# A beat-scheduled attention and mixture-of-experts kernel: x2's transposes share a PSUM bank with the first shift rows one beat later, experts start one beat later, the W1 load and the front stages move forward

## The chip, the cores and the metric

One core of one Trainium2 chip. The metric is the device time of one execution in microseconds (us). The kernel before takes 264.89 us, the median of 3 runs (264.34 to 266.52).

## The reference, cut to what matters

Input x and a context, each 8 batches x 256 tokens x 128 channels, float32. Sixteen heads of width 8, then 8 experts of hidden width 256, of which each token uses two.

```python
x = x + mha(layernorm(x), ctx, ctx)          # Q, K, V, softmax over 256 keys, output projection Wo
n = layernorm(x)
probs = softmax(n @ Wr + br)                  # 8 experts
cw = top-2 of probs, the rest zero
h = relu(n @ W1[e] + b1[e])                   # 128 -> 256, for every expert
x = x + sum_e cw[e] * (h @ W2[e] + b2[e])
```

## The kernel before

Everything is written out by hand, engine by engine, with semaphores. Each of the five engines runs one loop over **beats** t = 0 to 45 (`FIRST_BEAT` to `LAST_BEAT`). A batch n reaches a stage at beat 4n + (the stage's number), and the numbers stand in one table at the top (L32 to L35). Four beats make one batch, so most of the program is a repeating pattern of four beats. In this text **position 0, 1, 2, 3** is a beat's number modulo 4.

What a batch goes through, with its beats before the change:

- STATS (-10), NORM (-9), IN_T (-7), PROJECT (-6), STACK (-5): layer norm statistics on VectorE, the constants on GpSimd (`inverse_root`), the normalised `xn` on ScalarE, its transposes with the context's on TensorE, the projections to query, key and value (two matmuls `wq_grouped`, `wk_grouped` into PSUM tile `misc`, and V), then on ScalarE four passes `q_whole`, `k_whole`, `q_hi`, `k_hi` (`take_query_key`), on GpSimd `q_lo`, `k_lo`, and six DMAs of 128 KB that lay the parts out in `Qs` and `Ks` (`stack`). This text calls these the front stages. `later` restricts these numbers to batches 4 to 7 (`EARLY` = 4); batches 0 to 3 take them in the first beats.
- MAXIMA (0 to 3): TensorE computes the scores once, VectorE takes the row maxima (`negm`, L997). SHIFTS (2 and 4): the maxima of one half of the heads are split on GpSimd (`negm_parts`), transposed on TensorE into `misc`, copied by ScalarE (`take_shift`) and sent by a DMA into a row of `Qs`. SCORES (3 to 6): TensorE computes the shifted scores, ScalarE the exponentials (`probs`, L797). The first half of a batch's scores waits for the first shift rows (`shifts_in[0]`), the second half for the second.
- VALUES (4 to 7), HEADS (7), CONTEXT (8): probabilities times V, the transposes back, the division, the output projection, the residual and second layer norm (VectorE `residual`, GpSimd `inverse_root`, ScalarE `x2n`).
- X2_T and ROUTER (9): TensorE transposes `x2n` into `misc[:, 0:256]`, ScalarE copies it twice (`x2T`, `x2T_hi`), TensorE computes the router's logits, VectorE picks the best two (`top_two`, `rank`, `choose`, before the beat's gates), ScalarE `router_exp`, GpSimd `combine_weights` (eight small operations). COMBINED (10): the weights `cw` are transposed, stored to HBM and broadcast back over all partitions by SyncE's DMAs.
- HIDDEN (11 to 14) and DOWN (12 to 15): per beat four hidden tiles. A tile is three matmuls (L1324), a gate on VectorE (`g_t`, L1010), a split on ScalarE (`g_hi`, L773) and GpSimd (`g_lo`, L678), and one beat later three matmuls that sum up the output (L1337). BIAS2 (14) adds the bias, OUT (16) transposes and adds the result.

`late` and `experts` add one beat to HIDDEN, DOWN, BIAS2 and OUT of batches from `LATE` = 4 on:

```python
        if t == BEATS * n + beat + (n >= LATE):
            return Batch(n)
```

So beat 27 (after batch 3's last hidden tiles in beat 26) has no hidden tiles, and beat 28 has hidden tiles but no down matmuls.

Within a beat TensorE's queue holds: the first pair of score runs, the values, the small transposes into `misc`, the second pair of score runs (which waits for the exponentials of the first), the output projection or the router, the bias, four times (hidden, down), and at the end heads, input transposes or projections. Hidden tiles and maxima take three PSUM banks in turn (`TURNS`): hidden tile 3 waits for the gate of hidden tile 0 (`turn_taken`). `misc` is one bank; `take_bank` makes each use wait until the last use was read out. The uses of one call share the bank: the second shift rows lie beside the context's transposes, the first shift rows (`misc[:, 0:256]`) beside those of `cw` (`misc[:, 256:512]`).

The weights are prepared while the first beats run: SyncE loads W2 early and W1 in four pieces in beats 4 to 7 (`LOAD_W1`, each after a wait on the exponentials). `w1_in` is the tile `cw_b` of even batches, used as a landing place. ScalarE rounds two pieces per beat in beats 5 to 8 (`weights_high`, `w_hi`), GpSimd makes the rest in beats 6 to 9 (`weights_low`, `w_lo`), and in beat 7 (`FOLD_BIAS`) it adds the output bias to four batches of x (`add_bias`, L673). The shift rows of batches 0 and 1 are sent from ScalarE's DMA queue (`FIRST_SHIFTS` = 2), those of later batches from SyncE's.

## Time and profile before

| | |
|---|---|
| median of 3 runs | 264.89 us |
| the profiled execution | 266.29 us, of which the trace's span 264.5 us |
| TensorE busy | 233.3 us (88%) |
| VectorE, ScalarE, GpSimd busy | 191.0 us (72%), 181.8 us (69%), 158.9 us (60%) |
| mean granted TensorE clock | 0.973 of full speed |

Times in the profile are microseconds from the span's start. PE is TensorE's matmuls, PEld its weight loads, DVE VectorE, ACT ScalarE, POOL GpSimd, SP SyncE. A "q" behind an engine marks its DMA queue. Matmul ends are modelled, so a gap between the starts of two matmuls is surer than a busy time. In square brackets stands how long the engine sat idle before an instruction, and whose signal came last.

The beats can be found by their first score matmuls (L1383, L1389): beat 4 starts at 29.99, beat 9 at 53.89, beat 11 at 68.38, beat 12 at 74.18, beat 20 at 128.56, beat 24 at 155.73, beat 27 at 175.25, beat 28 at 179.45, beat 29 at 185.9.

### The profile page before, as it was taken

The page shows a single profiled execution, that of the slowest core. Times are in us where ns is not written, and L with a number is a line of the kernel's source. Part 1 is how long each engine was busy: PE and PEld are TensorE (multiplying, and loading weights), DVE is VectorE, ACT ScalarE, POOL GpSimd, SP SyncE. Part 2 cuts the span into 40 slices and gives each one's busy share as a digit, 9 for nine tenths or more (in the row PEclk, how much of TensorE's full clock was granted, in tenths as well). Part 3 has the DMA queues.
Part 4 walks back from the last instruction along what each step waited for, and adds up shares of the span by engine and source line. Part 5 has one row for each costly group of instructions (what it writes and reads, how often), then busy time and mean ns, then how long its engine had stood idle before and what let it go on. Part 6 is the DMA issues. An engine that isn't in the chain of part 4 may idle for free.

```text
span 264.5 us, 6241 instructions
## 1 busy us (share of the span) xinstructions
PE 233.3 (88%) x2188; PEld 181.6 (69%) x2188; DVE 191.0 (72%) x482; ACT 181.8 (69%) x453; POOL 158.9 (60%) x335
## 2 busy tenths in 40 slices
PE   6785886959889999999999999998999999988994
PEld 6663453536567777777777777776767767987993
DVE  7577567654687778777877687888787576786993
ACT  4377366775887879777967797685877687474651
POOL 6677505497367866776667666751776455365351
PEclk9999799895999999999999999999999999999999
DMA  5467117000350043113410441032005002000200
GB/s 176 139 203 228 49 48 227 11 5 20 129 195 5 20 180 128 45 21 133 158 38 1 93 175 62 0 87 103 0 5 160 6 21 74 11 0 25 79 22 20
DMA packets 15679, 20.49 MB, mean 77 GB/s; under 512 B 2640, under 2 KB 12832, under 8 KB 15520
## 3 DMA queue, kind: packets, MB, share of 16 engines
q1 hardware_dynamic: 14704, 19.63, 23.1%
q10 hardware_dynamic: 944, 0.46, 0.6%
q8 instruction: 18, 0.29, 0.5%
q14 instruction: 13, 0.11, 0.1%
HBM read 11.89 MB, written 1.11 MB: 49 GB/s over the span
## 4 chain that ended last, share of the span: by engine, by line
PE 51%; ACT 21%; DVE 12%; issue 6%; POOL 5%; DMA 4%; ACTq 1%; POOLq 0%
PE turn_bank L1324 11%; PE y_bank L1337 9%; PE s_bank L1383 8%; ACT probs L797 7%; PE o_bank L1358 6%; PE misc L1194 5%; DVE negm L997 4%; ACT g_hi L773 4%; DMA Qs<-shift_rows 3%; DVE g_t L1010 3%; ACT x2n L767 3%; PE y_bank L1309 2%; PE o_bank L1337 2%; PE turn_bank L1389 1%; DVE stats L987 1%
## 5 line engine op out<-in xcount | busy, mean ns | idle before, releaser
L997 DVE TENSOR_REDUCE negm<-turn_bank 128x2 f32<-128x512 f32 x128 | 82.5, 687 | 43.6 <-PE turn_bank L1389 43.3
L678 POOL TENSOR_TENSOR g_lo<-g_t,g_hi 128x256 fp32r<-128x256 f32 x104 | 74.5, 745 | 24.4 <-ACT g_hi L773 24.3
L797 ACT ACTIVATE probs<-s_bank 128x512 f32<-128x512 f32 x128 | 68.8, 589 | 12.5 <-PE s_bank L1383 11.2
L773 ACT ACTIVATE g_hi<-g_t 128x256 fp32r<-128x256 f32 x128 | 51.2, 416 | 34.5 <-DVE g_t L1010 33.8
L1010 DVE SCALAR_TENSOR_TENSOR g_t<-turn_bank,b_neg,cw_b 128x256 f32<-128x256 f32 x128 | 56.2, 477 | 9.8 <-PE turn_bank L1324 9.0
L1383 PE MATMUL s_bank<-Qs,Ks 32*128 32x256 f32 x256 | 35.0, 337 | 12.0 <-ACT probs L797 6.3
L1324 PE MATMUL turn_bank<-x2T_hi,w_hi 128*128 128x256 f32 x128 | 41.2, 322 | 4.1 <-DVE g_t L1010 3.6
L1383 PEld LDWEIGHTS s_bank<-Qs,Ks 32*128 32x128 f32 x256 | 21.1, 190 | 27.4 <-ACT probs L797 14.7
L1358 PE MATMUL o_bank<-probs,v_pad 128*32 128x256 f32 x512 | 36.3, 403 | 0.0
L1324 PE MATMUL turn_bank<-x2T_lo,w_hi 128*128 128x256 f32 x128 | 35.8, 279 | 0.0
L1324 PE MATMUL turn_bank<-x2T_hi,w_lo 128*128 128x256 f32 x128 | 35.8, 279 | 0.0
L1389 PE MATMUL turn_bank<-Ks,Qs 32*128 32x256 f32 x256 | 33.5, 325 | 1.2 <-DMA Qs<-q_hi 0.7
L1337 PE MATMUL y_bank<-g_hi,w_lo 128*128 128x256 f32 x112 | 31.8, 284 | 0.7 <-DVE g_lo L1072 0.7
L1337 PE MATMUL y_bank<-g_lo,w_hi 128*128 128x256 f32 x112 | 31.4, 280 | 0.0
L1337 PE MATMUL y_bank<-g_hi,w_hi 128*128 128x256 f32 x112 | 31.4, 280 | 0.0
L1324 PEld LDWEIGHTS turn_bank<-x2T_hi,w_hi 128*128 128x128 f32 x128 | 24.1, 188 | 9.5 <-DVE g_t L1010 6.0
L1324 PEld LDWEIGHTS turn_bank<-x2T_lo,w_hi 128*128 128x128 f32 x128 | 24.2, 189 | 0.0
L1324 PEld LDWEIGHTS turn_bank<-x2T_hi,w_lo 128*128 128x128 f32 x128 | 24.1, 188 | 0.0
L639 POOL CAST negm_parts<-negm 128x16 fp32r<-128x16 f32 x16 | 3.7, 231 | 31.8 <-DVE negm L997 31.8
L1389 PEld LDWEIGHTS turn_bank<-Ks,Qs 32*128 32x128 f32 x256 | 21.2, 190 | 2.2 <-DVE negm L997 1.0
L1337 PEld LDWEIGHTS y_bank<-g_hi,w_lo 128*128 128x128 f32 x112 | 21.0, 188 | 1.2 <-DVE g_lo L1072 0.9
L1358 PEld LDWEIGHTS o_bank<-probs,v_pad 128*32 128x32 f32 x512 | 13.8, 113 | 10.7 <-issue 1.6
(171 smaller groups left out, 420.0 us busy)
## 6 DMA issues: line engine op xcount, KB each, us to landing
cw_b<-cw_scratch SPq DMA_DIRECT2D x6, 768.0 KB, 5.7
cw_b<-cw_scratch SPq DMA_DIRECT2D x10, 256.0 KB, 3.9
Ks<-k_hi SPq DMA_DIRECT2D x16, 128.0 KB, 2.1
Qs<-q_hi SPq DMA_DIRECT2D x14, 128.0 KB, 2.2
x_all<-in_x_dram SPq DMA_DIRECT2D x8, 128.0 KB, 3.2
Ks<-k_lo SPq DMA_DIRECT2D x8, 128.0 KB, 2.1
Qs<-q_lo SPq DMA_DIRECT2D x8, 128.0 KB, 2.1
cw_b<-in_L_ffn_W_dram SPq DMA_DIRECT2D x1, 1024.0 KB
```

The source lines that it names most:

```text
L678: pool.tensor_tensor(g_lo[:, n % G_BUFS, :], g_t[:, n % G_BUFS, :], g_hi[:, n % G_BUFS, :].bitcast(F32), ALU.subtract).then_inc(g_lo_ready ...
L767: act.activation(dst[:, t, :], x_all[:, NT * b.n + t:NT * b.n + t + 1, :], ACT.Identity, bias=nmr[:, ln, t:t + 1], scale=rstd[:, ln, t:t + ...
L773: act.activation(g_hi[:, n % G_BUFS, :], g_t[:, n % G_BUFS, :], ACT.Copy).then_inc(g_hi_ready, 1)
L797: act.activation(probs[:, h % P_BUFS, :, :], s_bank[h % 2][:, :, :], ACT.Exp, scale=EXP_SCALE).then_inc(p_ready, 1)
L997: dve.tensor_reduce(negm[:, b.par, :, maxima_head(b, h)], scores_bank(b, h), AX.X, ALU.max, negate=True).then_inc(negm_ready, 1)
L1010: dve.scalar_tensor_tensor(g_t[:, n % G_BUFS, :], hidden_bank(b, n), b1_neg[:, n:n + 1], cw_b[:, b.par, e, :], op0=ALU.max, op1=ALU.mult)\
L1194: return pe.transpose(dst, src, ident[0:src.shape[0], 0:src.shape[0]])
L1324: last = pe.matmul(hidden_bank(b, n), w[:, n, :], xT[:, b.par, :], start=k == 0, stop=k == 2)
L1337: last = pe.matmul(y_of(b), w[:, n, :], g[:, n % G_BUFS, :], start=n == 0 and k == 0, stop=n == TILES - 1 and k == 2)
L1358: last = pe.matmul(o_bank[cols, g, :], padded[:, head // 2, 16 * j:16 * j + 32], probs[:, n % P_BUFS, k, :], start=j == 0 and k == 0, stop ...
L1383: last_s = pe.matmul(s_bank[j][:, t, :], Ks[s.buf][rows, quad, t * P:(t + 1) * P], Qs[s.buf][rows, quad, :], start=True, stop=True)
L1389: last_m = pe.matmul(scores_bank(m, k + j)[:, t, :], Qs[m.buf][rows, quad, t * P:(t + 1) * P], Ks[m.buf][rows, quad, :], start=True, stop= ...
```

## The change

It rewrites the table and follows it up:

- Front stages of batches 4 to 7: STATS -10 to -12, NORM -9 to -11, IN_T -7 to -10, PROJECT -6 to -8, STACK -5 to -7, the context's load -10 to -13. Input transposes now stand at position 2, projections at position 0, `take_query_key` and `xn` at position 1. The load of x for batch 4 moves into the small loads at the start.
- X2_T and ROUTER 9 to 10, COMBINED 10 to 11: the transposes of x2 are no longer alone in `misc`; they share it with the first shift rows, which move into `misc[:, 256:512]`. The last batch keeps its own beats (`ending`).
- HIDDEN, DOWN, BIAS2, OUT 11, 12, 14, 16 to 12, 13, 15, 17, with `LATE` = 8, which no batch reaches: batches 0 to 3 one beat later, batches 4 to 7 in the beats they had. The gap moves from beat 27 to beat 11.
- W1's four pieces are issued in one go behind the stacks of batches 1 and 2, with no wait, ahead of beat 0's loop.

```diff
-STATS, NORM, IN_T, PROJECT, STACK, LOAD_CTX, LOAD_X, ADD_BIAS = -10, -9, -7, -6, -5, -10, -13, -6
+STATS, NORM, IN_T, PROJECT, STACK, LOAD_CTX, LOAD_X, ADD_BIAS = -12, -11, -10, -8, -7, -13, -13, -6
 MAXIMA, SHIFTS, SCORES, VALUES = 0, (2, 4), 3, 4
-HEADS, CONTEXT, X2_T, ROUTER, COMBINED = 7, 8, 9, 9, 10
-HIDDEN, DOWN, BIAS2, OUT = 11, 12, 14, 16
+HEADS, CONTEXT, X2_T, ROUTER, COMBINED = 7, 8, 10, 10, 11
+HIDDEN, DOWN, BIAS2, OUT = 12, 13, 15, 17
...
-LATE = 4
+LATE = 8
...
+                load_x(Batch(EARLY), x_loaded)
...
             stack(Batch(2))
+            load_hidden()
             for t in beats:
...
-                if 0 <= t - LOAD_W1 < SPLITS:
-                    sp.wait_ge(p_ready, QUAD * (t - SCORES))
-                    load_hidden(t - LOAD_W1)
...
-                act.activation(shift_rows[:, half, :], misc[0:2 * HG, half * S:half * S + S], ACT.Copy).then_inc(shift_ready[half], 1)
+                act.activation(shift_rows[:, half, :], misc[0:2 * HG, S:2 * S], ACT.Copy).then_inc(shift_ready[half], 1)
...
             def x2_transposes(b):
-                take_bank(("x2T", b))
+                if b.n == LAST:
+                    take_bank(("x2T", b))
...
-                                                    ("cwT", before_last(t, COMBINED)), ("shift0", at(t, SHIFTS[0]))) if of]
+                                                    ("cwT", before_last(t, COMBINED)), ("shift0", at(t, SHIFTS[0])),
+                                                    ("x2T", before_last(t, X2_T))) if of]
```

How it moves instructions, at three places. First ScalarE's queue before the change, from a beat at position 3 (15) into position 0 (16). `q_whole` to `k_hi` are the query and key passes of a front stage, `xn` is the first layer norm, `yT` the experts' result:

```order
L797 ACTIVATE probs<-s_bank 128x512 x2
L879 ACTIVATE q_whole<-misc,bqk 128x256
L881 ACTIVATE k_whole<-misc,bqk 128x256
L887 ACTIVATE q_hi<-q_whole 128x256
L888 ACTIVATE k_hi<-k_whole 128x256
L773 ACTIVATE g_hi<-g_t 128x256 x4
L964 ACTIVATE yT<-y_bank 128x256
L767 ACTIVATE xn<-x_all,nmr,rstd 128x128 x2
L797 ACTIVATE probs<-s_bank 128x512 x2
L818 ACTIVATE ctxT<-misc 128x256
L777 ACTIVATE shift_rows<-misc 16x256
```

The same queue in the changed kernel, from a beat at position 1 (13) into position 2 (14):

```order
L878 ACTIVATE q_whole<-misc,bqk 128x256
L880 ACTIVATE k_whole<-misc,bqk 128x256
L886 ACTIVATE q_hi<-q_whole 128x256
L887 ACTIVATE k_hi<-k_whole 128x256
L772 ACTIVATE g_hi<-g_t 128x256 x4
L766 ACTIVATE xn<-x_all,nmr,rstd 128x128 x2
L796 ACTIVATE probs<-s_bank 128x512 x2
L776 ACTIVATE shift_rows<-misc 16x256
L821 ACTIVATE x2T<-misc 128x256
L822 ACTIVATE x2T_hi<-misc 128x256
L796 ACTIVATE probs<-s_bank 128x512 x2
```

The block of query and key passes, splits and `xn` has moved by two positions, and the two copies of x2's transposes now stand in the beat right behind it.

Second, GpSimd's queue in beats 7 to 9 before the change (`w_lo` are the weights' low parts, `rstd` to `nmr` the end of an `inverse_root`, `negm_parts` the split maxima, `rsum_e` the first operation of `combine_weights`):

```order
L673 TENSOR_TENSOR x_all<-x_all,bo_b 128x256 x4
L624 TENSOR_TENSOR w_lo<-cw_b,w_hi 128x512 x2
L598 TENSOR_TENSOR neg_mean<-mv,minus_one 128x2
L599 TENSOR_TENSOR var_eps<-mv,eps 128x2
L602 TENSOR_TENSOR rstd<-var_eps,half_power 128x2
L605 TENSOR_TENSOR nmr<-neg_mean,rstd 128x2
L624 TENSOR_TENSOR w_lo<-cw_b,w_hi 128x512 x2
L630 TENSOR_TENSOR x2T_lo<-x2T,x2T_hi 128x256
L639 CAST negm_parts<-negm 128x4x4
L641 TENSOR_TENSOR negm_parts<-negm,negm_parts 128x4x4
L649 TENSOR_TENSOR rsum_e<-psum_e,minus_one 128x2
```

and in the changed kernel, the same beats from the first `inverse_root` on:

```order
L597 TENSOR_TENSOR neg_mean<-mv,minus_one 128x2
L598 TENSOR_TENSOR var_eps<-mv,eps 128x2
L601 TENSOR_TENSOR rstd<-var_eps,half_power 128x2
L604 TENSOR_TENSOR nmr<-neg_mean,rstd 128x2
L623 TENSOR_TENSOR w_lo<-cw_b,w_hi 128x512 x2
L597 TENSOR_TENSOR neg_mean<-mv,minus_one 128x2
L598 TENSOR_TENSOR var_eps<-mv,eps 128x2
L601 TENSOR_TENSOR rstd<-var_eps,half_power 128x2
L604 TENSOR_TENSOR nmr<-neg_mean,rstd 128x2
```

A second `inverse_root`, that of batch 5's first layer norm, has come in between the weights and the split maxima of beat 9; behind it the passes `q_lo`, `k_lo` of batch 4 and the last `w_lo` pair now stand before `x2T_lo` and `rsum_e`.

Third, SyncE's DMA queue around the W1 load, as the difference of the two:

```order
 L471 DMA Ks<-k_lo 32x4x256
-L455 DMA x_all<-in_x_dram 128x256
-L498 DMA cw_b<-in_L_ffn_W_dram 128x512
+L500 DMA cw_b<-in_L_ffn_W_dram 128x512 x4
+L458 DMA c_cur<-in_ctx_dram 128x256
 L471 DMA Qs<-q_hi 32x4x256 x2
 L471 DMA Ks<-k_hi 32x4x256 x2
 L471 DMA Qs<-q_lo 32x4x256
 L471 DMA Ks<-k_lo 32x4x256
-L498 DMA cw_b<-in_L_ffn_W_dram 128x512 x2
```

The pieces of W1 that stood behind the stack of batch 3 stand ahead of it.

## Rows read from the trace of the kernel before

**Rows 1.** The page's part 1: busy time, share of the span, instructions
```profile
PE 233.3 (88%) x2188; PEld 181.6 (69%) x2188; DVE 191.0 (72%) x482; ACT 181.8 (69%) x453; POOL 158.9 (60%) x335
```

**Rows 2.** Windows (bounds, length, busy PE PEld DVE ACT POOL, PEclk, DMA): beats 9-11, 20-23, 27, 28
```profile
53.90:74.18 20.28, 16.66 (x144) 11.02 (x145) 11.77 (x35) 14.05 (x35) 13.92 (x29) 0.83 0.20 67
128.56:135.22 6.66, 6.48 (x67) 4.99 (x66) 6.08 (x16) 4.80 (x13) 4.41 (x9) 1.00 0.43 143
135.22:142.98 7.76, 6.98 (x67) 5.51 (x67) 5.66 (x20) 5.93 (x18) 5.80 (x14) 1.00 0.00 1
142.98:149.95 6.97, 6.97 (x71) 5.64 (x71) 4.33 (x8) 5.22 (x13) 5.88 (x10) 1.00 0.12 21
149.95:155.73 5.78, 5.60 (x61) 4.38 (x61) 4.33 (x8) 5.51 (x14) 1.91 (x5) 1.00 0.62 187
...
175.25:179.45 4.20, 3.99 (x53) 2.90 (x52) 2.81 (x5) 3.33 (x7) 2.34 (x5) 1.00 0.80 216
179.45:185.90 6.45, 5.23 (x55) 3.62 (x54) 6.02 (x16) 3.71 (x10) 1.05 (x3) 1.00 0.13 47
```

**Rows 3.** Timeline of GpSimd in beats 8 to 10 (start, us, what)
```profile
50.13 2.78 POOL L673 TENSOR_TENSOR x_all<-x_all,bo_b 128x256 f32<-128x256 f32 x4 [0.61 <-DVE bo_b L1164]
52.87 2.51 POOL L624 TENSOR_TENSOR w_lo<-cw_b,w_hi 128x512 fp32r<-128x512 f32 x2
...
56.70 2.49 POOL L624 TENSOR_TENSOR w_lo<-cw_b,w_hi 128x512 fp32r<-128x512 f32 x2
...
61.44 0.73 POOL L649 TENSOR_TENSOR rsum_e<-psum_e,minus_one 128x2 f32<-128x2 f32 x1 [0.63 <-ACT pexp L828]
...
63.64 2.50 POOL L624 TENSOR_TENSOR w_lo<-cw_b,w_hi 128x512 fp32r<-128x512 f32 x2
```

**Rows 4.** Timelines: shift rows sent from ScalarE, and TensorE behind them
```profile
32.97 0.58 ACTq L781 DMA_DIRECT2D Qs<-shift_rows  x1
34.89 0.39 PE L1383 MATMUL s_bank<-Qs,Ks 32*128 32x256 f32 x2 [0.94 <-DMA Qs<-shift_rows]
40.99 0.54 ACTq L781 DMA_DIRECT2D Qs<-shift_rows  x1
44.63 0.38 PE L1383 MATMUL s_bank<-Qs,Ks 32*128 32x256 f32 x1 [2.42 <-DMA Qs<-shift_rows]
```

**Rows 5.** Timeline of TensorE: x2's transposes in beat 9 and in beat 21
```profile
57.80 0.41 PE L1194 MATMUL misc<-ident,x2n 128*128 128x128 f32 x2 [2.17 <-ACT x2n L767]
...
136.89 0.44 PE L1194 MATMUL misc<-ident,x2n 128*128 128x128 f32 x2
137.70 0.39 PE L1383 MATMUL s_bank<-Qs,Ks 32*128 32x256 f32 x2 [0.37 <-ACT probs L797]
...
138.38 0.61 PE L1280 MATMUL misc<-wr,x2T 128*128 128x8 f32 x4
138.84 0.36 PE L1324 MATMUL turn_bank<-x2T_hi,w_hi 128*128 128x256 f32 x1
```

**Rows 6.** Timeline of TensorE: two hidden tiles, input transposes, projections (beats 21, 22, 28)
```profile
141.63 0.39 PE L1324 MATMUL turn_bank<-x2T_hi,w_hi 128*128 128x256 f32 x1 [0.41 <-DVE g_t L1010]
142.45 0.38 PE L1194 MATMUL misc<-ident,xn 128*128 128x128 f32 x2
148.55 0.59 PE L1251 MATMUL misc<-inT,wq_grouped 128*128 128x256 f32 x2
185.06 0.38 PE L1324 MATMUL turn_bank<-x2T_hi,w_hi 128*128 128x256 f32 x1 [0.89 <-DVE g_t L1010]
```

**Rows 7.** Timeline of ScalarE from beat 23 into beat 24
```profile
152.19 1.09 ACT L797 ACTIVATE probs<-s_bank 128x512 f32<-128x512 f32 x2
...
154.67 1.32 ACT L773 ACTIVATE g_hi<-g_t 128x256 fp32r<-128x256 f32 x4
155.90 0.36 ACT L964 ACTIVATE yT<-y_bank 128x256 f32<-128x256 f32 x1
156.28 1.09 ACT L797 ACTIVATE probs<-s_bank 128x512 f32<-128x512 f32 x2
```

More of the change, by code:

```diff
@@ L52 @@
 SPLITS, SPLIT_HI_FROM, SPLIT_LO_FROM = 4, 5, 6
-BIAS_SUM, FOLD_BIAS, LOAD_W1 = range(3, 7), 7, 4
+BIAS_SUM, FOLD_BIAS = range(3, 7), 7
 BUSY_IDENT, BUSY_LOADS, BUSY_STACK, BUSY_BEATS = 6, 4, 8, 2
@@ L494, in load_down, with load_hidden @@
                     sp.dma_start(b2_in[k * E:(k + 1) * E, :], b2).then_inc(w2_loaded, 16)
-            def load_hidden(k):
-                rows = slice(k * TILES // SPLITS, (k + 1) * TILES // SPLITS)
-                sp.dma_start(w1_in[:, rows, :], W1[:, rows, :]).then_inc(w1_loaded, 16)
+            def load_hidden():
+                for k in range(SPLITS):
+                    rows = slice(k * TILES // SPLITS, (k + 1) * TILES // SPLITS)
+                    sp.dma_start(w1_in[:, rows, :], W1[:, rows, :]).then_inc(w1_loaded, 16)
             def stack(b):
@@ L573, in _ @@
                 b = later(t, LOAD_X)
-                if b:
-                    if b.n > EARLY:
-                        sp.wait_ge(stat_ready[0], b.n)
+                if b and b.n > EARLY:
+                    sp.wait_ge(stat_ready[0], b.n)
                     load_x(b, x_loaded)
@@ L1198, in shift_transposes @@
                 for t in range(NT):
-                    last = transpose(misc[0:2 * HG, half * S + t * P:half * S + (t + 1) * P],
+                    last = transpose(misc[0:2 * HG, S + t * P:S + (t + 1) * P],
                                      negm_parts[:, half, t, :, :, :].rearrange("p b a q -> p (b a q)").bitcast(F32))
@@ L1485, in _ @@
                     context_transposes(b)
+                b = before_last(t, X2_T)
+                if b:
+                    x2_transposes(b)
                 b = at(t, SHIFTS[0])
@@ L1494, in _ @@
                     out_transposes(b)
-                b = before_last(t, X2_T)
-                if b:
-                    x2_transposes(b)
                 b = early(t, 1)
```

## The prediction

> **What bounds the kernel now.** I read the page's busy times first, then the windows of single beats, and last the timelines around the waits. TensorE is busy for 88% of the span and no other engine for more than 72% [rows 1]. The reader is to see that the middle of the program repeats every four beats and takes 6.66 + 7.76 + 6.97 + 5.78 = 27.17 us at positions 0 to 3 [rows 2]. These beats are unequal because the small work is. At position 2 TensorE has work all the time (its busy time, 6.97, is the beat's), at position 1 it has not (6.98 of 7.76) [rows 2]. Three places where it waits are touched by the change.
>
> First, beats 9 to 11: 20.28 us with a granted clock of 0.83, and in beat 9 TensorE idles 2.17 us in front of x2's transposes [rows 2, 5]. x2n is late because GpSimd, in its own order, first adds a bias to four batches (2.78) and makes two weight pieces (2.51) [rows 3]. Second, the hole: beat 27 has no hidden tiles and takes 4.20, and beat 28 takes 6.45 though it has no down matmuls, since hidden tile 3 waits 0.89 for the gate of tile 0 with nothing to fill [rows 2, 6]. Third, position 1: from the start of x2's transposes to the next score matmul 137.70 - 136.89 = 0.81 us pass, of which the transposes need 0.22 (a pair of the same kind stands 0.22 before its successor elsewhere; I take it as an estimate from the 0.11 us steps); tile 3 then waits 0.41 behind the router's VectorE work [rows 5, 6]. The last release in front of 137.70 is the exponentials', not x2n's: ScalarE is late there as a whole [rows 5].
>
> **The change, part by part.** The sum goes by stretches of beats, against the profiled execution (266.29 us, span 264.5), 1.40 us above the median of 264.89.
>
> *Up to beat 9: 0.* W1's pieces no longer run beside the shift rows of batch 1. These took 44.63 - 40.99 = 3.64 us from issue to use, and those of batch 0, with little beside them, 34.89 - 32.97 = 1.92 [rows 4]. So up to 1.7 us is to be had, at least 0 if the stack of batch 3 alone makes them slow. Batch 4's xn (two passes, about 0.8 us) now stands on ScalarE ahead of that very shift row, so I take 0.9. It is given back in beat 8: the projections of batch 4 (149.95 - 148.55 = 1.40 us [rows 2, 6]) now stand at its end, and `take_bank` holds them until the residual of batch 0 was added, which nothing hides there, as there are no hidden tiles yet. Bounds for this stretch: -1.5 to +1.0; I take 0, between.
>
> By the Trainium skill (DMA: Bandwidth & Descriptors, "Queues, rings and completion order") each DMA engine takes turns between queues packet by packet, so a small transfer from ScalarE's queue should not have to sit out what SyncE has queued. By this rule the W1 move would bring nothing; the trace's 3.64 against 1.92 speaks against it, but cannot tell W1's bytes from the stack's.
>
> *Beats 9 to 11: -4.4.* Beat 9 loses the 2.17 us wait, the transposes and the router. What is late next is GpSimd. Its queue from 56.70 on, in the changed order: w_lo pair 2.5, batch 5's root 1.3 (what lies between 52.87 + 2.51 and 56.70), split maxima 0.5 (two small passes, an estimate), q_lo and k_lo 1.4 (an x_all pass of the same shape is 2.78 / 4 = 0.70), w_lo pair 2.5, x2T_lo 0.7, the router's combination 63.64 - 61.44 = 2.2 [rows 3]: 56.7 + 11.1 = 67.8. The transposes of cw in beat 11 wait for that; behind them come the second scores, their exponentials (1.1 [rows 7]) and the heads, so beat 12 starts near 69.8. It started at 74.18 [rows 2], without the first quarter of hidden tiles, which now belongs to beat 12. Bounds: if ScalarE's x2n in beat 9 and xn of batch 5, which waits for its root until 60.5, add up in place of overlapping, it starts at 71.5; if GpSimd gains the 0.9 of the shift rows, at 68.9.
>
> *Beats 12 to 28: -2.1.* Before: 185.90 - 74.18 = 111.72 [rows 2]. After, position by position from 27.17:
> - 0: 6.66 + 1.40 (projections) - 0.3 (output transposes of the early batches) - 0.3 (ScalarE is no longer behind) = 7.45.
> - 1: 7.76 - 0.81 (x2T with its wait) - 0.46 (router, 138.84 - 138.38) - 0.41 - 0.53 (input transposes, 142.98 - 142.45) + 0.2 (output transposes) = 5.7 [rows 2, 5, 6].
> - 2: 6.97 - 0.3 (cw) - 0.3 (bias) - 1.40 + 0.22 (x2T) + 0.46 + 0.53 = 6.2, then + 0.5 for the router's VectorE work, and ScalarE's lateness. From the second exponentials to the next beat's first ones ScalarE needs 156.28 - 152.19 = 4.1 us, with xn 0.8 more in place of yT's 0.4 [rows 7], against about 3.5 on TensorE; I take 0.8 us of wait. 7.5.
> - 3: 5.78 + 0.2 (cw) + 0.3 (bias) - 0.2 = 6.05.
>
> The new period is 26.7, 0.5 less. The x2T copies (two, about 0.6 us) stand between exponentials of position 2 on ScalarE; the 0.8 holds them. Beats 12 to 28 are then beat 12 without down matmuls 7.1, beats 13 to 15 19.25, beats 16 to 19 26.7, 20 to 23 26.2 (no input transposes in 22), 24 to 27 24.2 (no projections, inputs or query passes: 1.40 + 0.53 + 0.6 less) and beat 28 6.2: 109.65. The hole costs about 4 us in beat 11 as it did in beat 27; the 0.89 wait of beat 28 finds down matmuls to fill it, and beat 12 takes it over.
>
> *Beats 29 to the end: -1.0.* The same beats carry the same experts. x2T and router leave position 1 of beats 29 and 33, where the wait is as in beat 21 (about 0.6 each), and cw's transposes enter beats 31 and 35 (0.2 each). The last batch's own chain is untouched.
>
> *Allowance: +1.5.* A sum by positions misses small waits between engines; I take 0.1 us for each of the 17 beats that it was made for, with 0 and 0.35 as its ends.
>
> Sum: 0 - 4.4 - 2.1 - 1.0 + 1.5 = -6.0 us. From the profiled 266.29 that is 260.3, from the median 258.9.
>
> **The rivals.**
>
> *The middle gains nothing.* Query passes, splits and xn are one block on ScalarE; moved from position 3 to 1, it ends in front of the beat that now holds shift copy, x2T copies and the router's exponentials. If the wait there is 1.3 rather than 0.8 us, the period stays 27.2, and only the front's 4.4 and the tail's part, less the allowance, are left: -4.0, 260.9. For it speaks that the last release at 137.70 is ScalarE's [rows 5]; against it that ScalarE is busy for 21.5 of 27.17 us in a period (4.80 + 5.93 + 5.22 + 5.51) [rows 2].
>
> *Nothing measurable.* The front's gain goes too: beat 12 starts at 71.5 and the period is 0.4 longer than before: -2.7 + 1.6 + 0.1 = -1.0, 263.9.
>
> *Slower: the stack in front of the first shift rows.* SyncE now issues a stack (one zero fill and six 128 KB transfers) between positions 1 and 2 and right behind it the first shift rows, on which the next beat's scores wait. The stack's end waits for q_lo and k_lo on GpSimd. From the first query pass to the shift row's issue I count 5.4 us; with 1.92 to 3.64 to land [rows 4] it arrives 7.3 to 9.0 us after, and TensorE needs it about 8.0 after. Up to there it costs nothing, beyond it each us costs four times, once for each of batches 4 to 7. The far end, 1.0 us late, gives 4 us, and if the splits on GpSimd make the low parts later by another 2, 12: 258.9 + 12 = 270.9. For it: the same adjacency stands in the kernel before at positions 3 and 0 with no wait on the DMA in the middle; that also speaks against it, the slack being similar.
>
> *The clock.* The granted clock is 0.83 over beats 9 to 11 [rows 2], behind TensorE's idle stretch of beat 9; a light beat 11 could let it fall again where the experts start. By the Trainium skill (TensorE: Matmul & The Clock Gate, "Part 1") an idle engine falls to 1.2 GHz and has to work to get back. But beat 27, as light (4.20 us), has a granted clock of 1.00 [rows 2], so I give this 1.0 us at most and no case of its own.
>
> **How the numbers follow.** Forecast 0.62 (256 to 261.5 by the terms' bounds, if not all fall one way), middle gains nothing 0.14, nothing measurable 0.14, slower 0.10. One per cent, 262.2 to 267.5, is about what a measurement here can tell from no change. Faster: 0.62 + 0.14 + 0.01 of the third = 0.77; same the other 0.13 of it and 0.01 of the slower case (one where the rows come just late) = 0.14; slower 0.09. The range reaches from 255.0 (the allowance 0, beat 12 at 68.9, up to beat 9 -1.5, together -3.9) to 263.6, just short of the third case; about 0.2 is left out.
>
> **What would show it.** In the profile of the changed kernel: beat 9 without an idle x2T wait and near 4 us; the cw transposes of beat 11 released by GpSimd near 67.8; beat 12 from about 69.8; the four positions near 7.45, 5.7, 7.5, 6.05; beat 28 near 6.2 with down matmuls; the shift row of batch 1 about 2 us from issue to use. The prediction is wrong if scores at position 3 wait for a shift row's DMA, if position 2 takes over 8 us, or if beat 12 starts after 72.

## The result, and the profile after

The changed kernel takes 262.95 us (median of 11 runs, 261.97 to 265.23). The kernel before, run beside it, takes 264.89 (median of 11, 263.63 to 269.13). The ratio is 0.9915 with a 95% interval of 0.9886 to 0.9944: a gain of 1.5 to 3.0 us. It is faster, but by a third of what was forecast (258.9). It lies inside the range of 255.0 to 263.6, near its slow end, and by the prediction's own classes (262.2 to 267.5 is "same") it is the outcome that was given 0.14.

The profiled execution was the longest of the 11: 265.23 us, span 263.4, mean granted clock 0.966. The first row is the page's part 1; it answers [rows 1] and says little, for TensorE's share is the same 88%. The other rows are windows (bounds, length, busy PE PEld DVE ACT POOL, PEclk, DMA): beats 9 to 12, the period of beats 16 to 19, beats 27 and 28, which answer [rows 2], and beats 29 and 30. The traced executions are not typical ones: this one and the changed kernel's second (264.11) are both longer than the other ten runs of the changed kernel, and the second trace of the kernel before (263.94) is shorter than all 11 runs beside it.

```profile
PE 232.6 (88%) x2192; PEld 180.6 (69%) x2192; DVE 190.8 (72%) x482; ACT 179.8 (68%) x453; POOL 158.3 (60%) x335
```

```profile
53.90:57.84 3.94, 3.12 (x37) 2.01 (x36) 2.50 (x4) 3.36 (x8) 3.78 (x7) 1.00 0.00 0
57.84:65.06 7.22, 4.56 (x49) 2.71 (x50) 4.05 (x13) 5.32 (x17) 6.58 (x12) 0.96 0.33 111
65.06:70.91 5.85, 5.85 (x42) 3.38 (x42) 3.02 (x7) 3.93 (x10) 3.03 (x10) 0.50 0.10 27
70.91:79.87 8.96, 7.85 (x62) 5.32 (x61) 6.59 (x19) 4.61 (x11) 2.05 (x7) 0.79 0.43 148
...
99.06:106.68 7.62, 7.29 (x73) 5.97 (x73) 6.54 (x19) 5.15 (x14) 3.86 (x9) 1.00 0.39 140
106.68:112.60 5.92, 5.92 (x61) 4.64 (x60) 4.52 (x9) 4.85 (x14) 3.65 (x10) 1.00 0.18 47
112.60:120.12 7.52, 6.74 (x69) 5.17 (x69) 5.65 (x20) 6.01 (x20) 6.11 (x14) 1.00 0.32 107
120.12:126.02 5.90, 5.90 (x65) 4.65 (x65) 4.33 (x8) 5.04 (x13) 5.42 (x10) 1.00 0.14 26
...
171.64:177.52 5.88, 5.88 (x65) 4.65 (x64) 4.57 (x9) 5.04 (x13) 5.09 (x11) 1.00 0.03 6
177.52:183.83 6.31, 5.98 (x66) 4.76 (x65) 5.66 (x15) 3.84 (x10) 2.56 (x7) 1.00 0.60 170
183.83:190.46 6.63, 5.99 (x61) 4.64 (x60) 4.76 (x10) 5.01 (x12) 4.18 (x9) 1.00 0.06 20
190.46:197.06 6.60, 6.00 (x66) 4.74 (x65) 5.39 (x20) 4.66 (x15) 4.06 (x9) 1.00 0.02 6
```

The reader is to see that beat 9 has lost its wait (3.94 us), that the four positions are near the forecast (7.62, 5.92, 7.52, 5.90 for 7.45, 5.7, 7.5, 6.05), that beat 27 has filled up and beat 28 is 6.31 for 6.2. Two rows stand out. Beat 10 takes 7.22 us of which TensorE works 4.56. Beats 11 and 12 have a granted clock of 0.50 and 0.79: in beat 11 TensorE is busy throughout because it runs at 1.2 GHz.

TensorE's waits from beat 13 to the last beat of the pattern (the two largest; waited for: us in total, times, longest us) answer [rows 5, 6]:

```profile
PE s_bank L1383 <- ACT probs L796: 3.1, 6, 0.9
PE misc L1280 <- ACT x2T_hi L822: 2.8, 6, 0.6
```

The waits for the gate `g_t` (0.41 and 0.89 in [rows 6]) are gone. In their place the router waits for the copies of x2T. The shift row of batch 1 is issued at 42.21 and used at 44.09, 1.9 us later, with no wait for it ([rows 4] had 3.64).

What holds beat 10 is in the timelines of TensorE, ScalarE and SyncE's queue; GpSimd's, the last, answers [rows 3].

```profile
60.20 0.39 PE L1193 MATMUL misc<-ident,negm_parts 128*16 128x128 f32 x2 [0.48 <-POOL negm_parts L640]
61.64 0.38 PE L1383 MATMUL s_bank<-Qs,Ks 32*128 32x256 f32 x1 [1.05 <-ACT probs L796]
...
65.06 0.57 PE L1383 MATMUL s_bank<-Qs,Ks 32*128 32x256 f32 x1 [0.75 <-DMA Qs<-shift_rows]
```

```profile
59.75 0.88 ACT L766 ACTIVATE xn<-x_all,nmr,rstd 128x128 f32<-128x128 f32 x2 [0.47 <-POOL nmr L604]
60.53 1.06 ACT L796 ACTIVATE probs<-s_bank 128x512 f32<-128x512 f32 x2
61.48 0.36 ACT L776 ACTIVATE shift_rows<-misc 16x256 fp32r<-16x256 f32 x1
```

```profile
59.30 1.19 SPq L471 DMA_DIRECT2D Qs<-q_hi  x2
...
62.46 0.60 SPq L471 DMA_DIRECT2D Ks<-k_lo  x1
63.11 0.63 SPq L541 DMA_DIRECT2D Qs<-shift_rows  x1
```

```profile
55.87 2.50 POOL L623 TENSOR_TENSOR w_lo<-cw_b,w_hi 128x512 fp32r<-128x512 f32 x2
...
59.52 0.19 POOL L604 TENSOR_TENSOR nmr<-neg_mean,rstd 128x2 f32<-128x2 f32 x1
...
61.47 2.50 POOL L623 TENSOR_TENSOR w_lo<-cw_b,w_hi 128x512 fp32r<-128x512 f32 x2
...
67.30 0.22 POOL L663 TENSOR_TENSOR cw<-cw,cw_hi 128x16 f32<-128x16 f32 x1
```

The combined weights are ready at 67.5, near the forecast's 67.8, in part by luck: GpSimd's queue started 0.8 us earlier than counted (55.87 for 56.70), and waited 0.6 us for the router's exponentials, which the sum did not have. But beat 10 is held earlier, twice. Batch 5's `nmr` comes at 59.71 behind two weight pieces, ScalarE's xn waits for it, and the exponentials that the second scores need stand behind xn on ScalarE: 1.05 us. Then SyncE takes 59.30 to 63.11 to issue the six transfers of batch 4's stack, and batch 2's first shift row, copied by 61.84, stands behind them; TensorE waits 0.75 us for it. That is the mechanism of the slower rival, in one place and not in four.

Where the time went, by stretches, as the change in length of the two profiled executions, and of a second execution of each kernel (b_again, a_again below):

| stretch | forecast | profiled pair | second pair |
|---|---|---|---|
| up to beat 9 | 0 | 0.0 | +1.7 |
| beats 9 to 11 | -4.4 | 20.28 to 17.01: -3.3 | 19.60 to 16.86: -2.7 |
| beats 12 to 28 | -2.1, and +1.5 allowed | 111.77 to 112.92: +1.2 | 111.76 to 111.98: +0.2 |
| beats 29 to 35 | -1.0 | 42.81 to 43.84: +1.0 | 42.79 to 43.84: +1.1 |
| span | -6.0 | 264.5 to 263.4: -1.1 | 262.1 to 262.3: +0.2 |

The last batch's own chain is 35.7 us in all four. Beat 28 of the kernel before is 6.50 us here; the last bound of its row in [rows 2] is 0.04 early.

### The profile page after: what moved, and what is told of

Same layout as the page of the kernel before. It is cut to its first block, busy times and chain, and to the rows that moved or that the text cites. A ratio compares the mean times of both kernels' runs of the same rounds, so it can differ in the third digit from the quotient of the medians.

```text
span 263.4 us, 6250 instructions
## 1 busy us (share of the span) xinstructions
PE 232.6 (88%) x2192; PEld 180.6 (69%) x2192; DVE 190.8 (72%) x482; ACT 179.8 (68%) x453; POOL 158.3 (60%) x335
## 4 chain that ended last, share of the span: by engine, by line
PE 57%; ACT 17%; DVE 9%; POOL 6%; issue 5%; DMA 2%; SPq 1%; ACTq 1%; POOLq 0%
PE turn_bank L1324 15%; PE y_bank L1337 12%; PE o_bank L1358 9%; PE s_bank L1383 7%; PE misc L1193 6%; ACT probs L796 5%; ACT g_hi L772 3%; DVE negm L996 2%; ACT x2n L766 2%; PE o_bank L1337 2%; DMA Qs<-shift_rows 1%; SPq L471 1%; PE misc L1280 1%; DVE g_t L1009 1%; ACT shift_rows L776 1%
## 5 line engine op out<-in xcount | busy, mean ns | idle before, releaser
L772 ACT ACTIVATE g_hi<-g_t 128x256 fp32r<-128x256 f32 x128 | 51.3, 416 | 35.7 <-DVE g_t L1009 34.9
L1324 PE MATMUL turn_bank<-x2T_hi,w_hi 128*128 128x256 f32 x128 | 40.6, 317 | 1.0 <-DVE g_t L1009 0.9
L1358 PE MATMUL o_bank<-probs,v_pad 128*32 128x256 f32 x512 | 36.9, 408 | 0.0
L1324 PE MATMUL turn_bank<-x2T_lo,w_hi 128*128 128x256 f32 x128 | 35.7, 279 | 0.0
L1324 PEld LDWEIGHTS turn_bank<-x2T_lo,w_hi 128*128 128x128 f32 x128 | 24.2, 189 | 0.0
L597 POOL TENSOR_TENSOR neg_mean<-mv,minus_one 128x2 f32<-128x2 f32 x16 | 3.1, 195 | 34.1 <-DVE mv L990 33.1
```

The costliest lines, as they stand in the source:

```text
L772: act.activation(g_hi[:, n % G_BUFS, :], g_t[:, n % G_BUFS, :], ACT.Copy).then_inc(g_hi_ready, 1)
L1324: last = pe.matmul(hidden_bank(b, n), w[:, n, :], xT[:, b.par, :], start=k == 0, stop=k == 2)
L1358: last = pe.matmul(o_bank[cols, g, :], padded[:, head // 2, 16 * j:16 * j + 32], probs[:, n % P_BUFS, k, :], start=j == 0 and k == 0, stop ...
```

## The experiments

Ten edited kernels and each of the two kernels once more, in three groups; the kernel before ran beside each group (medians 265.46, 265.42 and 265.83 us), so ratios are the surer comparison. The changed kernel's is 0.9915. "Changed kernel with" is an edit of the kernel after, "kernel before with" of the one before.

**1. More filler on TensorE, on each kernel (a_busy, b_busy).** `keep_busy` matmuls, which compute nothing that is used, stand in each of beats 8 to 11 (8 to 10 in the kernel before); now there are eight of them in such a beat in place of two.

```diff
-BUSY_IDENT, BUSY_LOADS, BUSY_STACK, BUSY_BEATS = 6, 4, 8, 2
+BUSY_IDENT, BUSY_LOADS, BUSY_STACK, BUSY_BEATS = 6, 4, 8, 8
```

> The changed kernel with 8 instead of 2 filler matmuls at the end of beats 8 to 11. Theory 1 (the clock): in the profile of the changed kernel TensorE ran at a granted 0.50 over beat 11 and most of beat 12 (65 to 75 us), which made them 5.9 and 8.9 us long instead of the 4.4 and 7.1 of my sum. With the filler the clock stays up there, beats 11 and 12 together lose 2 to 3 us and the kernel takes 260 to 261. Theory 2 (ScalarE's lateness and small waits eat the gain everywhere, the clock is a bystander): the filler moves nothing or costs up to 1 us; 263 to 264.

> The kernel before with the same 8 filler matmuls in beats 8 to 10. Theory 1: it had only 3.4 + 6.8 us at half clock between beats 7 and 10, where it mostly waits for GpSimd anyway, so it gains less, 0 to 1 us: 264 to 265. If it gains as much as the changed kernel does (2 to 3 us), the clock does not explain the missing part of the change's gain.

Changed kernel with it: 263.51 us, ratio 0.9923 (0.9896 to 0.9951). Kernel before with it: 266.05, 1.0012 (0.9973 to 1.0051). Windows of a_busy, beats 11 and 12:

```profile
65.69:70.84 5.15, 4.67 (x55) 3.39 (x55) 2.58 (x4) 3.57 (x8) 2.63 (x10) 1.00 0.11 29
70.84:78.10 7.26, 6.08 (x61) 4.57 (x60) 6.54 (x19) 4.55 (x11) 2.04 (x6) 1.00 0.50 185
```

The granted clock is 1.00, beat 13 starts at 78.10 in place of 79.87, and the runs lie closer (262.70 to 263.88). Beat 12 at full clock is 7.26, near the forecast's 7.1. So the 8.96 of the profiled execution is the clock: there TensorE needs 4.83 us from the start of the beat to its first hidden tile, at half clock for most of it, and here 3.25. The median gains nothing from the filler: most runs of the changed kernel were not hit as its profiled execution was, and the filler costs something itself (beat 9 starts at 54.65 in place of 53.90, beat 10 at 59.21 in place of 57.84). In the kernel before it is alike: in b_busy's trace the clock is 1.00 and beats 9 to 11 take 17.9 us in place of 19.6 in b_again (experiment 6), but beat 8 is 0.6 longer, and the median is no better. The first theory was right on the clock and wrong on the time (260 to 261, 264 to 265).

**2. x2n behind the first exponentials of position 1 (a_x2n).** ScalarE in the changed kernel, for all batches but the last:

```diff
-                if t == CONTEXT + 1:
-                    normalise(Batch(0), 1, x2n, x2n_ready)
+                b = before_last(t, CONTEXT + 1)
+                if b:
+                    normalise(b, 1, x2n, x2n_ready)
...
-                if b and b.n:
+                if b and b.n == LAST:
                     normalise(b, 1, x2n, x2n_ready)
```

> The changed kernel, but ScalarE normalises x2 behind the first exponentials of the next beat (position 1), as it does for batch 0, and no longer ahead of them. x2's transposes come one beat later now, so nobody needs it sooner. Theory 3 (ScalarE's order at position 1): in beats 25, 29 and 33, where no projections hide it, the second scores wait 0.9 us for exponentials that stand behind x2n; these beats go from 6.63 to about 5.8 and the kernel gains 2 to 3 us, 260 to 261. Rival: x2n then delays the second exponentials by the same 0.8 us, the wait moves into the next beat and nothing is gained, 263.

261.37 us, ratio 0.9864 (0.9819 to 0.9909). ScalarE at the start of beat 25, the changed kernel first, then with the edit:

```profile
159.26 0.87 ACT L766 ACTIVATE x2n<-x_all,nmr,rstd 128x128 f32<-128x128 f32 x2
160.04 1.06 ACT L796 ACTIVATE probs<-s_bank 128x512 f32<-128x512 f32 x2
```

```profile
157.35 1.08 ACT L796 ACTIVATE probs<-s_bank 128x512 f32<-128x512 f32 x2
158.30 0.88 ACT L766 ACTIVATE x2n<-x_all,nmr,rstd 128x128 f32<-128x128 f32 x2
```

Beats 25, 29 and 33 fall from 6.63, 6.63, 6.20 to 5.92, 5.91, 5.44 us, 2.2 together, and no other beat from 13 on moves. With x2's transposes one beat later, x2n no longer has to come first, and where it still did, it kept the second scores waiting (0.64 us at 161.15). In beats 13, 17 and 21 this wait is hidden, since TensorE still has the projections at the end of the beat in front of them (position 0) while ScalarE works on x2n; beats 24, 28 and 32 have none.

**3. The experts' step alone, on the kernel before (b_hole).** The kernel before with HIDDEN, DOWN, BIAS2, OUT = 12, 13, 15, 17 and LATE = 8; router, x2's transposes and front stages stay.

> The kernel before with the experts of batches 0 to 3 one beat later and the gap gone from beat 27 (HIDDEN 12, DOWN 13, BIAS2 15, OUT 17, LATE 8), nothing else. My sum gave this part about 0: the gap costs about 4 us wherever it is, beat 28's 0.89 us wait goes and beat 12 takes one over. Theory 1 would have it gain less than nothing where the gap makes TensorE idle long enough for the half clock: 265 to 266. Theory of the prediction: 264.5 to 265.

266.01 us, ratio 1.0029 (0.9994 to 1.0064). Beat 27 rises from 4.20 to 5.87, beat 28 falls from 6.50 to 6.31; against b_again (below) beats 13 to 28 take 106.1 us for 105.0, and beats 9 to 12 25.2 for 26.3. The step of the experts brings nothing by itself: the hole moves from beat 27 to beat 11.

**4. W1's load (b_w1, a_w1).** The kernel before with W1 in one go behind the stack of batch 2, and the changed kernel with it in four pieces in beats 4 to 7, as before:

```diff
# b_w1
-            def load_hidden(k):
+            def load_hidden():
+                for k in range(SPLITS):
...
             stack(Batch(2))
+            load_hidden()
...
-                if 0 <= t - LOAD_W1 < SPLITS:
-                    sp.wait_ge(p_ready, QUAD * (t - SCORES))
-                    load_hidden(t - LOAD_W1)
```

> The kernel before, with W1 loaded in one go behind the stack of batch 2, as in the changed kernel, and nothing else. Theory (W1's bytes were never what the shift rows waited for): the shift row of batch 1 already took its long and its short time in runs that differed in nothing near it (beat 6 5.9 us in the kernel before, 4.3 in the same kernel with more filler), so beat 6 lies between 4.3 and 5.9, and the time is 264.5 to 266, ratio 0.997 to 1.001. Rival (W1 beside them is what made them slow): beat 6 takes 4.3 us in the profile, the shift row of batch 1 about 2 us from issue to use, and the time is 1 to 1.6 us shorter, 263.9 to 264.5, ratio 0.994 to 0.996. A second rival (W1 in one go delays the stacks or the loads of x behind it): a beat from 3 to 8 gets longer by over 0.5 us.

> The changed kernel with W1 loaded in four pieces in beats 4 to 7, as before. Theory: within 0.3% of the changed kernel, 262.5 to 263.7, beats 4 to 8 the same within 0.5 us. Rival (W1's move is where the real 2 us came from): 1 us or more slower, 264 or more, with a shift row of batch 1 over 3 us from issue to use.

Kernel before with it: 264.56 us, ratio 0.9935 (0.9899 to 0.9970). Changed kernel without it: 264.10, ratio 0.9950 (0.9913 to 0.9987). The row of TensorE that waits for batch 1's shift row, in a_w1 and in b_w1 (the second beside [rows 4]), and ScalarE's rounding of W1 in beat 7 of b_hole:

```profile
45.19 0.38 PE L1384 MATMUL s_bank<-Qs,Ks 32*128 32x256 f32 x1 [1.08 <-DMA Qs<-shift_rows]
```

```profile
43.45 0.38 PE L1382 MATMUL s_bank<-Qs,Ks 32*128 32x256 f32 x1 [0.76 <-DMA Qs<-shift_rows]
```

```profile
48.47 1.15 ACT L789 ACTIVATE w_hi<-cw_b 128x512 fp32r<-128x512 f32 x2 [1.48 <-DMA cw_b<-in_L_ffn_W_dram]
```

The first theory, that W1 was innocent, falls. Beat 6 took 5.92 us twice, both times with W1's pieces beside the row (the kernel before, a_w1), and 4.27 to 4.38 in three other executions with the pieces there (b_again, b_busy, b_hole). From issue to use the row took 3.64 and 2.93 us in those two and 2.0 to 2.1 in these three. So with the pieces beside it the row is late in some executions and not in others. Without them it was late in none of nine: b_w1 has 4.25 for beat 6 and 1.98 for the row, and the changed kernel and its edits other than a_w1 have 4.9 with no wait for a DMA, since ScalarE's xn takes the time. The pieces cost in a second place as well. In the three executions of the kernel before and its edits in which the row was in time, ScalarE waits 0.6, 0.6 and 1.5 us in beat 7 for W1 itself, and the exponentials of beat 8 stand behind that; with W1 early no trace has this wait. Beats 6 to 8 together take 15.2, 13.7 and 14.5 us in the kernel before, b_again and b_hole, and 12.9 in b_w1: 0.8 to 2.3 less. In the changed kernel they take 14.7, and 15.1 in a_w1: only 0.4 less.

The ratios say the same. On the kernel before, W1's move is worth 0.65% (0.3 to 1.0), 1.7 us. On the changed kernel it is 0.35%, 0.9 us, and the two intervals overlap, so that it could be nothing. That the granted clock adds to it (the middle run of b_w1 has a mean of 0.971, that of the kernel before beside it 0.966) is seen, but not why. The traced execution of b_w1 took 270.33 us, its median is 264.56; its clock was 1.00 in beats 5 to 8, so that the readings of beats 6 to 8 stand. What made it long, for the larger part, is in the rows of its beats 27 to 29:

```profile
175.80:180.00 4.20, 3.99 (x49) 2.90 (x48) 2.82 (x5) 3.31 (x7) 2.33 (x5) 1.00 0.72 223
180.00:186.51 6.51, 5.25 (x56) 3.67 (x55) 6.06 (x16) 3.77 (x10) 1.06 (x4) 1.00 0.12 42
186.51:197.21 10.70, 10.70 (x64) 8.42 (x64) 5.91 (x20) 5.95 (x18) 7.41 (x18) 0.52 0.00 1
```

Behind the hole of beat 27 the clock fell to half in beat 29, which took 10.70 us in place of 7.34.

**5. GpSimd's weight pieces (a_lo), and with the edit of 2 (a_both).** The changed kernel with w_lo's second pair of pieces at the start of beat 7 and not at its end:

```diff
# GpSimd, the loop over beats
+                if t == SPLIT_LO_FROM + 1:
+                    weights_low(2)
+                    weights_low(3)
...
-                if 0 <= t - SPLIT_LO_FROM < SPLITS:
+                if 0 <= t - SPLIT_LO_FROM < SPLITS and t != SPLIT_LO_FROM + 1:
```

The expectations name the last two pieces and beats 8 and 9; what was moved is this pair alone, two of eight pieces.

> The changed kernel with the last two pieces of w_lo made by GpSimd at the start of beat 7, in an idle time of 5.9 us, and not in beats 8 and 9. Theory (GpSimd's queue sets the end of beat 10, so that TensorE has too little to do in beats 10 and 11 and is granted half its clock in beats 11 and 12): the combined weights are ready 2.5 us earlier, beat 10 takes 5.2 to 5.7 instead of 7.2, and the time is 260.5 to 261.5; if the half clock does not come either, another 1 to 2 us less in the profile, beats 11 and 12 then together 13 or less instead of 14.8. Rival (ScalarE's queue takes over in beats 9 to 11): beat 10 loses under 0.7 us, 262.3 to 263. Second rival (the work only moves, and the additions of the biases in beat 7 come later): beats 8 or 9 get longer by what beat 10 loses, 263.

> The two edits together: the last two pieces of w_lo in GpSimd's idle time in beat 7, and x2n of the middle batches on ScalarE behind the first exponentials of position 1. Theory: they touch different beats and add up, 1.6 us of x2n (261.4 against 263.0) and 1.5 to 2.5 of w_lo: 259 to 260, which is what the prediction had. Rival: the front is not bound by GpSimd, 261.0 to 261.6, as with x2n alone.

a_lo: 263.22 us, ratio 0.9892 (0.9837 to 0.9948), not to be told from the changed kernel. a_both: 260.78, ratio 0.9801 (0.9748 to 0.9855). ScalarE in beat 10 of a_lo:

```profile
59.06 0.86 ACT L769 ACTIVATE xn<-x_all,nmr,rstd 128x128 f32<-128x128 f32 x2
59.83 1.05 ACT L799 ACTIVATE probs<-s_bank 128x512 f32<-128x512 f32 x2
```

The root comes 1.3 us earlier (58.43), but ScalarE then has its own query block in front of xn, so the exponentials gain 0.7; and the shift row takes that back, since TensorE waits 1.3 us for it in place of 0.75. Beat 10 is 7.22 as before. So the first rival holds, and the second does not (beats 8 and 9 take 5.78 and 3.82): GpSimd, ScalarE and SyncE's queue are level there, and to speed up one shows the next. a_both came out between its two expectations. Beat 11 is short in it (4.88), with a clock of 0.67 over the beat; beat 12 is 7.27 in a_lo and in a_both.

**6. Each kernel once more (b_again, a_again).** No edit, one traced execution each.

> The kernel before once more, unchanged, for the trace of another execution. Theory (the execution that the prediction was worked out from had two disturbances that most do not have, which the prediction set off as 1.4 us of constant difference to the median): beat 6 takes 4.3 us and not 5.9, beat 9 starts at 52.1 to 52.5 and not 53.9, and the span is near 262.5. Rival (the difference lies in the granted clock alone): beat 6 takes 5.9 again, and the half clock covers fewer of beats 9 to 12.

> The changed kernel once more, unchanged. Theory: span 260.8 to 261.3, beats up to 11 as in the first execution within 0.3 us, beat 9 again at 53.9, and beat 12 7.3 us (full clock) and not 8.95. Rival: beat 12 takes 8 us or more again, and then the low clock is the rule and not the disturbance.

Spans 262.1 (263.94 us) and 262.3 (264.11 us). Windows of b_again, beats 6 and 9; windows of a_again, beats 9 to 12; and in beat 12 of a_again SyncE's queue with the store and the broadcast of the combined weights, and VectorE's gates.

```profile
38.54:42.91 4.37, 3.32 (x44) 1.82 (x44) 3.22 (x8) 3.75 (x9) 2.88 (x4) 1.00 0.42 137
52.23:60.00 7.77, 7.36 (x47) 4.95 (x47) 4.40 (x19) 5.04 (x14) 5.58 (x11) 0.53 0.01 2
```

```profile
53.91:57.87 3.96, 3.12 (x38) 2.01 (x37) 2.52 (x4) 3.37 (x8) 3.80 (x7) 1.00 0.00 0
57.87:65.08 7.21, 5.02 (x48) 3.00 (x48) 4.01 (x13) 5.32 (x17) 6.58 (x12) 0.90 0.33 111
65.08:70.77 5.69, 5.69 (x42) 3.37 (x42) 3.01 (x7) 3.95 (x10) 2.86 (x10) 0.52 0.11 27
70.77:78.80 8.03, 6.08 (x61) 4.57 (x61) 6.18 (x16) 4.57 (x11) 2.81 (x8) 1.00 0.50 165
```

```profile
68.98 0.31 SPq L524 DMA_DIRECT2D cw_scratch<-cwT  x1
72.60 0.80 SPq L533 DMA_DIRECT2D cw_b<-cw_scratch  x2
```

```profile
76.40 1.69 DVE L1009 SCALAR_TENSOR_TENSOR g_t<-turn_bank,b_neg,cw_b 128x256 f32<-128x256 f32 x4 [0.64 <-DMA cw_b<-cw_scratch]
```

In b_again beat 9 starts at 52.23, 1.7 us earlier than in the profile that the prediction used; in the changed kernel it starts at 53.9 in both executions. b_hole, which has the same program up to there, starts it at 53.78, with a fast beat 6 (4.27) and a beat 8 of 6.73 in place of 5.90: two executions of one program part in more than one place. Beat 11 is at half clock again in a_again, as in a_w1, a_x2n and a_lo (0.50 to 0.53): that is the rule there. Beat 12 is 8.03 us at a clock of 1.00. The expected 7.3 holds in a_x2n, a_lo and a_both (7.27). The 0.8 us on top are a DMA: the 8 KB store of the combined weights is issued at 68.98, the broadcast behind it only at 72.60, 3.6 us later (1.4 in the first execution, 2.1 in a_x2n), and the gates wait for the broadcast; the fourth hidden tile then waits 1.61 us in place of 0.85. In a_w1 the same gap is 3.4 us.

**7. The stack behind the shift rows (a_shift), and all edits together (a_four).** SyncE in the changed kernel:

```diff
-                b = later(t, STACK)
-                if b:
-                    stack(b)
                 for half in range(2):
                     b = at(t, SHIFTS[half])
                     if b and b.n >= FIRST_SHIFTS:
                         shift(b, half)
+                b = later(t, STACK + 1)
+                if b:
+                    stack(b)
```

a_four has this, the edits of a_both, and in beat 10 alone ScalarE's xn of batch 5 behind the second exponentials.

> The changed kernel, with SyncE issuing each stack one beat later, behind the first shift rows instead of ahead of them. Theory (SyncE takes until 63.1 to issue the six transfers of batch 4's stack, so batch 2's first shift row, ready at 61.8, lands at 65.0, and the scores of beat 11 wait 0.75 us for it): beat 11 starts 0.6 to 0.8 earlier, no beat from 13 on moves by over 0.1, and the time is 0.5 to 1 us below the changed kernel's 263: 262.0 to 262.5. Rival (the row is held by the copy on ScalarE, or what ends at 65.0 is something else): beat 11 starts at 65.0 as before, 263. Second rival (the stack, now later, is late for its own batch): a beat gets longer by over 0.3 us and the time is over 263.

> Four edits on the changed kernel: w_lo's second pair in GpSimd's idle time in beat 7, x2n behind the first exponentials of position 1, SyncE's stacks behind the first shift rows, and, in beat 10 alone, xn of batch 5 on ScalarE behind the second exponentials and not ahead of them. Theory (beat 10 was bound by ScalarE waiting for GpSimd's root, and by the shift row): the second scores of beat 10 at 60.0 to 60.4 instead of 61.0, beat 11 starts at 63.3 to 64.0 instead of 65.0, and the time is 1.2 to 1.8 us below that of the two edits alone (260.8): 259.0 to 259.6. Rival (what is gained in beat 10 is lost in beat 11, which waits for the combined weights of batch 0 until 66.6 or later): beat 12 starts within 0.3 us of 69.85, and the time is 260.5 to 261.

a_shift: 262.24 us, ratio 0.9856 (0.9819 to 0.9893). a_four: 258.67, ratio 0.9746 (0.9704 to 0.9788), the fastest version that was run. The shift row in SyncE's queue in a_shift, windows of a_shift (beats 10 and 11) and of a_four (beats 10, 11, 12), and two waits of a_four's TensorE in beats 10 and 11:

```profile
62.11 0.65 SPq L541 DMA_DIRECT2D Qs<-shift_rows  x1
```

```profile
58.08:64.94 6.86, 5.00 (x48) 3.14 (x48) 3.76 (x11) 4.98 (x13) 6.59 (x12) 0.89 0.11 28
64.94:69.98 5.04, 4.26 (x43) 2.43 (x42) 3.17 (x10) 4.14 (x12) 2.63 (x8) 0.81 0.54 169
```

```profile
57.74:63.35 5.61, 4.29 (x48) 2.76 (x49) 3.98 (x13) 5.04 (x15) 5.09 (x9) 1.00 0.16 40
63.35:68.19 4.84, 3.41 (x44) 2.05 (x43) 3.02 (x8) 3.87 (x12) 3.02 (x9) 1.00 0.56 179
68.19:75.45 7.26, 6.07 (x60) 4.57 (x60) 6.57 (x20) 4.29 (x10) 2.46 (x8) 1.00 0.47 165
```

```profile
62.79 0.41 PE L1199 MATMUL misc<-ident,xn 128*128 128x128 f32 x2 [0.64 <-ACT xn L769]
...
66.13 0.38 PE L1199 MATMUL misc<-ident,cw 128*16 128x128 f32 x2 [1.27 <-POOL cw L663]
```

With the row first, issued at 62.11 in place of 63.11, the wait for it is gone and beat 10 is 0.35 shorter. With the clock back sooner, so is beat 11 (5.04); beat 12 is 7.27. With xn out of the way too, and w_lo's pieces moved, beat 10 is 5.61. The order of xn was not tried by itself, so its share of the 1.6 us is the rest after the other edits. Beat 12 of a_four starts at 68.19; the forecast had 69.8 and 68.9 as its lower bound. The wait moves on to the combined weights (1.27 us), where the prediction had expected it. a_four's time is below what was expected of it (259.0 to 259.6). No beat from 13 on is longer for the stack's later issue.

Not tried: the front stages' move and the transposes' move each without the other. The context's, the weights' and the shift rows' transposes share `misc`, and in either half alone a use of `misc` waits for a reader on ScalarE that itself stands behind a later use.

## Why the prediction was off

*Beats 9 to 11, -4.4: direction right, 1.1 to 1.7 us too much.* Beat 9, the transposes, the router and GpSimd's 67.8 came as said (67.5). The step that failed is "what is late next is GpSimd" as the whole account: I followed one queue to the end of beat 11 and gave beat 10 no length of its own. It is 7.2 us because ScalarE's exponentials wait behind an xn that waits for GpSimd's root, and because the shift row stands behind the stack. I had both as other things: xn as part of a bound of 71.5, the stack as a rival that would strike batches 4 to 7. Experiment 7 takes both away and gets 1.6 us in beat 10, about the missing 1.1 to 1.7, though in one kernel with the edits of a_both.

*The clock: a case was missing.* The prediction gave it 1.0 us at most because beat 27, as light, kept 1.00 in [rows 2]. One trace was too little for that: in b_w1's the clock fell to half in beat 29, behind the same beats 27 and 28 with the same busy stretch in front (26.0 of 27.2 us in beats 20 to 23), and cost 3.4 us. What the engine did before does not settle it, in these traces. In front of beat 11 stands beat 10, in which TensorE works 4.56 of 7.22 us. Beat 11 was at half clock in both executions, and beat 12 for 3.8 us in the first ((1 - 0.79) x 2 x 8.96). Against a_four (4.84 and 7.26 at full clock, of which 1.27 are the wait for cw) beats 11 and 12 cost 2.7 us more in the profiled execution. In the second it is 1.6, of which 0.8 are the late store of the combined weights and not the clock. The Trainium skill (TensorE: Matmul & The Clock Gate, "Part 1") says that the clock makes the same kernel measure differently from run to run; the two executions, with the clock back at full speed in beat 12 in one and before it in the other, agree.

*Beats 29 to 35, -1.0: the sign was wrong, by 2.0 us.* (The term's own parts, two waits of 0.6 less two times 0.2, make -0.8.) The step that failed is that x2n was left in front of position 1's first exponentials at no cost. x2T's wait of 0.6 and its work of about 0.7 do leave position 1, and x2n puts back 0.7: beats 29 and 33 gain 0.7 and 0.6. And I had priced the wait that x2T leaves behind, but none where it arrives. Beats 30 and 34 rise from 5.62 and 5.20 to 6.60 and 6.09: by the moved transposes and router (0.7), and by a new wait of 0.3 to 0.6 us for the copies of x2T, which stand behind the shift rows' copy on ScalarE. Beat 35 is 0.4 longer, for 0.2 counted. Experiment 2 shows 1.5 of the 2.0 us to be one choice of order (beats 29 and 33; beat 25 gains 0.7 more).

*Beats 12 to 28, -2.1 with 1.5 allowed: right but for beat 12.* The new period is 26.96 for 26.7. From beat 13 to 29 the kernel takes 103.96 us, 1.4 more than the sum without the allowance. The allowance of 1.5 covers it, but not for its reason: no small waits are spread over the beats, 1.2 of the 1.4 are in beats 24 to 27 (25.4 for 24.2), and 0.7 of that is x2n in beat 25. The rival "the middle gains nothing" is close: 0.2 us a period.

*Up to beat 9, 0: right for the profiled pair, 1.7 us too good for another.* The costs there were counted from an execution in which the shift row of batch 1 came late. I took the 1.40 us between it and the median as a constant to be set off; b_again lacks it, mostly in beat 6 (4.37 for 5.92). Beat 9 of the changed kernel starts at 53.9 in both executions, since the xn of batch 4 and its projections set it (54.35 in a_w1, with the row late). b_w1, with W1 early but the front stages where they were, starts it at 52.1. So the front stages' move costs 1.8 us here and takes up what W1's gives, as the prediction said in kind (it had 0.9 for each). The change makes these beats no shorter, only steadier.

*Where the real 2 us come from.* By the traces, from beats 9 to 11 (2.7 to 3.3 us), with 0.5 from beats 12 to 28 where beat 12 is not hit (111.3 us in a_lo for 111.8 in b_again), less 1.0 in beats 29 to 35. That makes 2.2 to 2.8, and the medians differ by 1.9. The second pair of traces differs by only 0.2 because it sets an execution of the kernel before with a good start, 1.7 us better up to beat 9, against one of the changed kernel with the late store in beat 12. W1's move alone is worth 1.7 us on the kernel before, but the parts do not add: the front stages' move takes it up. The kernel before also loses more to the granted clock in its ordinary runs (the middle one of 29 has a mean of 0.965, the changed kernel's 0.974). No trace of such a run was taken, so this part is argued and not shown.

## What to carry to other kernels

When a wait goes, follow every engine that the beat needs next, not the one that was late: here GpSimd, ScalarE's order and SyncE's issue time (0.6 us for each transfer of a stack) were within a microsecond of each other, and moving GpSimd's work alone left the beat as it was. A step that is moved is to be priced where it arrives too, and when a consumer moves back, its producer can be moved back behind what is now more urgent. Read two executions of the kernel before, if there are two, before a stretch near the start is priced: 1.6 us of one beat was a DMA that was late that time. And a clock that held behind a hole in one trace can fall behind it in the next.
